# Reordering the first loads over two DMA queues in an eight-core attention and feed-forward kernel

### Which function is being tuned?

```python
h = layernorm(x)
q, k, v, g = h @ Wq, h @ Wk, h @ Wv, h @ Wg                 # 256, 256, 512, 512 columns
gk = log_sigmoid(h @ gk_w1 @ gk_w2 + gk_b2) / 16            # rank 16 gate
# 4 heads: qg = q*exp(cumsum gk)*scale, kg = k*exp(-cumsum gk), with a state that runs over the sequence
o = causal(qg @ kg.T) @ v + qg @ state
x = x + (rmsnorm(o) * norm_w * g * sigmoid(g)) @ Wo
x = x + gelu(layernorm(x) @ U1 @ V1 + b1) @ U2 @ V2 + b2
```

### Which lines change?

The second prefix tile is asked for by ScalarE, on its own queue, and behind it w1 alone (32 KB). ScalarE then waits until that tile has landed and asks for the rest of the pack, w2 with the two small vectors (129.5 KB). On SyncE's queue three prefix tiles are left, and the first pair of own tiles comes ahead of wk. The copy of w1 waits for its own semaphore, the copies behind it for that of the rest. Nothing that is computed is changed.

```diff
-        loads = ("small", "wk", ...
+        loads = ("w1", "small", "wk", ...
 @block.sync
-            def load_tokens(g, src):
+            def load_tokens(g, src, hs):
                 n = NT // len(x_in[g])
-                for h, arrived in enumerate(x_in[g]):
+                for h in hs:
                     js = slice(h * n, (h + 1) * n)
-                    sp.dma_start(x[g][:, js, :], src[:, js, :]).then_inc(arrived, 16)
+                    sp.dma_start(x[g][:, js, :], src[:, js, :]).then_inc(x_in[g][h], 16)
...
-            load_tokens(PRE, x_pre)
+            load_tokens(PRE, x_pre, (0, 2, 3))
+            load_tokens(OWN, x_own, (0,))
             load("wk", raw["wk"][:, :, :], wk_d)
-            load_tokens(OWN, x_own)
+            load_tokens(OWN, x_own, (1,))
 @block.scalar
+            act.dma_start(x[PRE][:, 1, :], x_pre[:, 1, :]).then_inc(x_in[PRE][1], 16)
+            act.dma_start(pack[:, W1_AT:W2_AT], small[:, W1_AT:W2_AT]).then_inc(in_of["w1"], 16)
             act.preload_act_table_set("softplus")
-            act.dma_start(pack[:, :], small).then_inc(in_of["small"], 16)
+            act.wait_ge(x_in[PRE][1], 16)
+            act.dma_start(pack[:, W2_AT:], small[:, W2_AT:]).then_inc(in_of["small"], 16)
...
+            act.wait_ge(in_of["w1"], 16)
+            act.activation(w1_split[:, :, :, :], w1, ACT.Copy).then_inc(w1_hi, 1)
             act.wait_ge(in_of["small"], 16)
-            act.activation(w1_split[:, :, :, :], w1, ACT.Copy).then_inc(w1_hi, 1)
             act.activation(w2_split[:, :], w2, ACT.Copy).then_inc(w2_hi, 1)
```

More of the change, by code:

```diff
@@ L145, in build @@
         x_in = [[sem(f"x_in_{g}{h}") for h in range(n)] for g, n in zip(BOTH, (2, 4))]
-        loads = ("small", "wk", "wq", "wv", "wg", "wo", "u1", "v1", "b1", "u2", "v2", "b2")
+        loads = ("w1", "small", "wk", "wq", "wv", "wg", "wo", "u1", "v1", "b1", "u2", "v2", "b2")
         in_of = {n: sem(f"in_{n}") for n in loads}
```

### What does the profiler show before the change?

The page is one execution under the profiler, slowest core; times in us unless marked ns, Lnnn a source line. Parts: engine busy times, 40 slices in busy tenths (PEclk is TensorE's granted clock), DMA queues, the critical chain, the costliest instruction groups (busy, mean ns, idle before and its releaser), DMA issues.

```text
span 77.3 us, 1352 instructions; the slowest of 8 cores (75.1 to 77.3 us)
## 1 busy us (share of the span) xinstructions
PE 69.7 (90%) x480; PEld 58.4 (75%) x480; DVE 48.2 (62%) x121; ACT 42.3 (55%) x99; POOL 28.3 (37%) x52
## 2 busy tenths in 40 slices
PE   4999457977999999999999999999999999999940
PEld 4999334736788888798899898788997987677620
DVE  0060669418979999998170889397996894140460
ACT  5040053599738997899860005998429347548000
POOL 5604158766074039920000000887025306920000
PEclk9999999999999999999999999999999999999999
DMA  0856999999700000000000000000000000000043
GB/s 3 232 141 155 269 307 282 335 354 193 176 11 0 8 0 4 4 4 0 0 8 0 0 0 0 0 0 0 8 0 0 0 0 0 0 8 0 0 144 128
DMA packets 3111, 5.37 MB, mean 69 GB/s; under 512 B 352, under 2 KB 1888, under 8 KB 3104
## 3 DMA queue, kind: packets, MB, share of 16 engines
q1 hardware_dynamic: 2960, 5.11, 23.6%
q10 hardware_dynamic: 144, 0.17, 0.7%
HBM read 4.75 MB, written 0.52 MB: 68 GB/s over the span
## 4 chain that ended last, share of the span: by engine, by line
PE 73%; DVE 6%; ACT 2%; POOL 1%; issue 1%; POOLq 0%
PE bank L739 8%; PE bank L696 5%; PE bank L832 5%; PE bank L917 5%; PE bank L698 5%; PE bank L697 5%; PE bank L872 4%; PE bank L790 4%; PE bank L907 3%; PE bank L842 3%; PE bank L808 3%; PE bank L887 3%; PE bank L925 3%; PE bank L859 2%; PE bank L908 2%; PE bank L850 2%
## 5 line engine op out<-in xcount | busy, mean ns | idle before, releaser
L930 PE MATMUL bank<-zeros 128*128 128x128 f32 x42 | 7.8, 369 | 1.1 <-POOL zeros L246 1.1
L930 PEld LDWEIGHTS bank<-zeros 128*128 128x128 f32 x42 | 7.6, 282 | 1.1 <-POOL zeros L246 1.1
L363 ACT ACTIVATE sq<-bank 128x128 f32<-128x128 f32 x16 | 4.2, 292 | 7.5 <-PE bank L842 7.4
L307 POOL TENSOR_TENSOR meansq<-ssq,eps_sum 128x4 f32<-128x4 f32 x4 | 0.8, 202 | 15.5 <-ACT sq L363 15.5
L474 DVE BATCH_NORM_STATS2 stats_pre<-x_pre 128x6 f32<-128x256 f32 x4 | 1.7, 419 | 7.1 <-DMA x_pre<-x_pre_dram 7.1
L619 DVE SCALAR_TENSOR_TENSOR gate<-bank,rrms,gate 128x128 f32<-128x128 f32 x16 | 4.5, 345 | 1.9 <-POOL rrms L309 1.3
L597 DVE COPY_PREDICATED probs<-causal,bank 128x512 f32<-128x512 uint32 x4 | 2.7, 734 | 4.5 <-PE bank L832 2.5
L907 PE MATMUL bank<-lowT_own,v_hi 128*128 128x256 f32 x16 | 4.2, 298 | 0.0
L309 POOL TENSOR_TENSOR rrms<-meansq,neg_half 128x4 f32<-128x4 f32 x4 | 4.0, 1008 | 0.3
L872 PE MATMUL bank<-wo,wg 128*128 128x256 f32 x16 | 4.1, 380 | 0.0
L832 PE MATMUL bank<-vals,probs 128*128 128x128 f32 x32 | 4.1, 281 | 0.0
(11 more groups left out here) (177 smaller groups left out, 208.5 us busy)
## 6 DMA issues: line engine op xcount, KB each, us to landing
x_pre<-x_pre_dram SPq DMA_DIRECT2D x4, 128.0 KB, 3.6
x_own<-x_own_dram SPq DMA_DIRECT2D x2, 256.0 KB, 7.3
wv<-wv_dram SPq DMA_DIRECT2D x1, 512.0 KB, 8.8
wg<-wg_dram SPq DMA_DIRECT2D x1, 512.0 KB, 10.6
wo<-wo_dram SPq DMA_DIRECT2D x1, 512.0 KB, 10.3
v<-v_dram SPq DMA_DIRECT2D x1, 512.0 KB, 12.4
out<-x_pre SPq DMA_DIRECT2D x4, 128.0 KB, 1.9
wk<-wk_dram SPq DMA_DIRECT2D x1, 256.0 KB, 6.8
```

What stands on the lines that cost most here:

```text
L363: s = act.activation(sq[:, hh, e], banks[SCORE_BANK[pair][hh]][:, e], ACT.Square, accum_out=ssq[:, j, 2 * m + hh:2 * m + hh + 1])
L930: mm(banks[WARM_BANK][:, 0:P], zeros[:, :], zeros[:, :], start=True, stop=True)
```

### What were the times without the change?

| | us |
|---|---|
| median of 3 runs (lowest, highest) | 79.12 (79.07, 79.43) |
| the profiled execution | 79.08 |
| its span on the slowest core, core 3 | 77.3 |
| spans of cores 0 to 7 | 76.8, 76.6, 75.1, 77.3, 75.6, 75.9, 76.4, 77.0 |
| PE busy | 69.7 (90%) |
| DVE, ACT, POOL busy | 48.2, 42.3, 28.3 |

### Faster or slower?

Slower: a run takes 6.3% more time than it did.

| | before | after |
|---|---|---|
| median, us (lowest, highest) | 79.12 (79.07, 79.43) | 84.06 (83.83, 84.65), 4 runs |
| ratio, 95% interval | | 1.063 (1.056 to 1.069) |
| slowest core's span, profiled execution | 77.3 | 82.9 (core 5) |
| TensorE busy on it | 69.7 | 70.4 |

The account below looks back on a forecast made before the run. Where the change acts, TensorE was taken to wait for its inputs. The terms summed to -0.1 to +0.35 us, taken as +0.2 with most surviving to the end: 79.3 us, range 78.4 to 80.1.

Parts of the forecast that it names:

- moves the end nearly one for one: VectorE's first remainder, at 11.22 us before, starts the chain that ended last; moving it moves the end nearly as much.
- share the engines: DMA ahead of wk: 127 KB more, or 256 KB where the late small weights run beside it, delaying wk 0.4 to 0.8 us.
- wk's landing plus 1.25 us: ScalarE's copy of wk (0.63) and rounded copy (0.60) follow wk's landing; first remainder at 11.15 to 11.55 us, against 11.22.
- lands 0.4 to 0.8 us later: wk on SyncE's queue behind an own pair: landing at 9.9 to 10.3 us, at about 0.8 us per 256 KB.
- the fourth prefix tile comes 0.5 to 1.0 us sooner: Prefix loads: tile asked for one issue (0.45 us) sooner, with 129 KB of small weights no longer ahead; gain 0.5 to 1.0 us.
- an earlier tile can bring only 0.16 us while wk lands no sooner: On ScalarE the copy of wk ended at 10.13, only 0.16 us before the first rounded copy, capping the tile's gain.
- The strongest case named for the other side: Shorter work ahead of the fourth tile relieves slow cores' queue; wk 0.5 us sooner, 78.5 us; faster by over 0.5%: 0.26.

### Why was the prediction wrong?

The prediction was 79.3 us and the kernel took 84.06. The main cause of the 6.3% is the late request for the rest of the small pack (w2 and two small vectors), together with ScalarE's program order. w2 was asked for only after the second prefix tile had landed, at about 4 to 4.6 us; by then SyncE had asked for 1.4 to 2.4 MB (three prefix tiles, the own tokens, wk, wq, and on some cores wv and wg), and the request landed about in the order of asking, at 12.3 to 15.2 us. ScalarE copies w2 ahead of wk and of the transposed prefix tokens, so all of them waited although wk was there at 7.9 us on the slowest core. With the request made right behind w1 the kernel took 80.27 us instead of 84.06. With the loads left as they were and only the work on the late small weights moved back (ScalarE's copies behind wk, the prefix tokens and the first own pair, GpSimd's remainder of w2 behind the own tokens' inverse deviations) it took 80.51.

Point by point:

- What moves the first remainder of the transposed prefix tokens (`xT_pre_lo`, on VectorE) moves the end nearly one for one: this held. On the slowest cores it went from 11.22 to 16.86 us and the span from 77.3 to 82.9, 5.6 us each.
- The step that failed is that the late small weights merely "share the engines" with wk, and that the first remainder then starts at wk's landing plus 1.25 us. The prediction charged them only as 129 KB more in front of wk and put their own landing at nothing, although ScalarE waits for them before it copies wk. In its place the runs showed a load that arrives after what was asked for before it on either queue: on the slowest core it landed at 15.2 us, 7.3 us after wk, and the first remainder began 1.6 us behind it. When SyncE held back everything from wq on, the same late request landed at 9.1 to 10.6 us, 0.3 to 0.4 us behind the second own pair on every core, and the kernel took 80.24 us.
- That wk, behind a pair of own tiles, lands 0.4 to 0.8 us later had the right sign and was too small. In the changed kernel it landed 1.0 us later on average over the cores (9.3 us against 8.4). With the own pair ahead of wk as the only change to the kernel before, the copy of wk began at 10.47 on the slowest core and on average 1.1 us later, and the kernel was 0.7% slower; with the whole change except the late ask it began at up to 11.29 and the kernel was 1.5% slower. In the full change this term is hidden: with wk put back in front and the late ask kept the kernel still took 83.80 us.
- That the fourth prefix tile comes 0.5 to 1.0 us sooner did not come true. On average over the cores it landed about 0.3 us sooner, and where it counts, on the latest core, its moments began at 8.45 us after the change and at 8.50 before. With the request for w2 early and wk in front, so that only the second queue and the split pack were left, the kernel took 1.003 (0.997 to 1.008) of the time before.
- That an earlier tile can bring only 0.16 us while wk lands no sooner took the first remainder to wait for its rounded copy. In the kernel before, that copy ended at 10.89 (10.29 + 0.60) and the remainder began at 11.22, behind the normalised tiles that VectorE was still writing (row below). With the own pair alone ahead of wk the copy of wk began 0.97 us later on the slowest core and the remainder only 0.40. This misreading is small beside the 5.6 us.

```profile
10.57 0.73 DVE L489 TENSOR_SCALAR xn_pre<-x_pre,mv_pre,rstd_pre 128x256 f32<-128x256 f32 x2 [0.60 <-POOL rstd_pre L274]
```

- The strongest case named for the other side was a faster one; a kernel slower by 5 us was not among the cases.

TensorE's clock is not what the time went to. In the changed kernel TensorE ran its matmuls of zeros and the transposes up to 9.8 us and then stood idle until 17.5. The windows of the changed kernel, slowest core (stretch, length, busy time and instructions of each engine, granted clock, DMA share, GB/s):

```profile
9.30:13.50 4.20, 0.47 (x5) 0.28 (x3) 0.00 (x0) 0.00 (x0) 0.00 (x0) 1.00 1.02 292
13.50:17.40 3.90, 0.00 (x0) 0.00 (x0) 0.54 (x1) 2.09 (x6) 1.44 (x2) 0.56 1.04 337
17.40:23.60 6.20, 5.41 (x20) 4.14 (x21) 3.38 (x13) 3.54 (x7) 3.33 (x6) 0.73 0.52 117
```

The grant fell to near half, the 1.2 GHz level, while TensorE had nothing to do, and the first four projections took 2.04 us together instead of 1.18. Yet the first gate matmul of the prefix started 6.75 us after the first remainder (16.86 to 23.61) against 6.73 before (11.22 to 17.95). The stretch runs through VectorE, GpSimd and ScalarE, so the slow matmuls fit into it. From 23.6 us to the end the granted clock was 0.99.

The Trainium skill, in "DMA: Bandwidth & Descriptors", section "Issuing engines are not separate DMA queues", says that DMAs from the scalar and sync engines run on the same 16 DMA engines and interleave. The trace agrees: on the slowest core the 144 packets of the late small request ran between 9 and 15 us among 529 of SyncE's, and moving a tile to ScalarE's queue brought nothing. The Trainium skill, on the same page ("DMA: Bandwidth & Descriptors"), section "Queues, rings and completion order", says that each DMA engine takes turns between the queues it has work for, packet by packet. By that rule the small late request, asked for at 4.61 us on the slowest core, would have been served beside SyncE's backlog and would have landed soon. Here it took up to 10.6 us and landed in the order of asking, and the measurement decides. From 5 to 9 us 398 packets of SyncE's queue ran on that core and none of the small request, so over 4 of the 10.6 us passed before it had a turn at all. What holds its packets back until then the runs do not show.

### What carries over to other kernels?

Here a load that was put off until something had landed joined the end of everything asked for by then, on the other queue too. Price such a load by when the load asked for just before it lands, not by its size. Then look at what the engine that waits for it has behind that wait in program order. A small weight that is needed late should be asked for early, or its consumer moved behind the work whose data comes first.

### What was not expected of the hardware?

- A 129.5 KB load asked for at 4.61 us on the idle second queue landed at 15.2 us, next to a 512 KB load asked for at 4.54 on the other queue; with SyncE's loads behind the first 1.15 MB held back it landed at 9.1 to 10.6 us.
- Its first packet ran only about 4 us or more after the asking, on every core, though nothing else was left on its queue from 4.9 us on; from 5 to 9 us the slowest core ran 398 packets of the other queue and none of this one.
- Asked for at 1.7 us the same load took 3.9 to 7.2 us to land, against 2.9 to 4.0 us for the undivided 161.5 KB pack asked for at 0.8 us.
